# A graph layer's second neighbour product, and the norm, routing and dispatch of the mixture of experts behind it, written as one block

### Which function is being tuned?

```
# graph stage of layer 1 (z = layernorm(x), adj 2048 x 2048 of zeros and ones)
y = adj @ normalised_adjacency((adj + adj.T) / 2)        # Coefficient2 is adj too
x = x + y @ z
# mixture of layer 1: 8 experts, 2 per token, capacity 512 tokens per expert
xf = layernorm(x); logits = xf @ Wr + br
topv, topi = top_k(logits, 2); gates = softmax(topv)
rank  = number of earlier tokens that chose the same expert    # cumsum - sel
keep  = rank < 512                                             # others are dropped
table[expert, rank] = xf of that token                         # the dispatch
out   = gelu(table @ W1 + b1) @ W2 + b2, weighted by the gate, added to x at the token
```

### What was edited?

The second call of graph_product, the third norm_stats and the second route are replaced by one block, product_route.

- adjT is loaded whole into SBUF (32 KB per partition) in four transfers of 2048 rows by 512 bytes, all issued at the start, in place of 32 transfers of 128 rows by 1024 bytes. Two short transfers (router weights, bias) stand behind the first of the four.
- The product is summed one row tile b at a time: a strip of ACT is now the 128 columns of b for all 16 j (128 x 2048, two buffers), and PE makes 16 x 2 matmuls into one accumulator (three banks in turn). Tiles 0 and 1 are summed together, j by j, since z_hi and z_lo are made at that time. Their strips stand on ACT behind the casts of tiles 6 and 9.
- When tile b is summed, DVE adds it to x and takes its statistics (finish). When the last tile of a group is finished the group is normalised. The groups are now six, of 4, 4, 3, 2, 2 and 1 tiles (TAKEN).
- Each product b is cut in four quarters; slot 4b + q stands behind quarter q. Tables give the slot at which PE does a group's transposes (TURN_AT, a tile per slot), scores, turning back and ranks. Slots 64 to 70 come when the product is over. ACT walks the same slots, with the next strip ahead of them.
- DVE chooses and places group 0 in the time of tiles 6 and 7, group 1 at 10 and 11, group 2 at 12 and 13, group 3 after tile 14, groups 4 and 5 after tile 15. POOL dispatches a group when it is placed. x is written to DRAM by group.
- On each engine the tile's chain of instructions is that of route, but the cast into get_from, which nothing reads here, is gone.

```diff
+PARTS = 4
+TAKEN = [slice(0, 4), slice(4, 8), slice(8, 11), slice(11, 13), slice(13, 15), slice(15, 16)]
+TAKEN_OF = [g for g, tiles in enumerate(TAKEN) for _ in range(tiles.start, tiles.stop)]
+TURN_AT = [20, 36, 47, 55, 62, 66]
+SCORE_AT = [25, 41, 51, 58, 64, 67]
+BACK_AT = [27, 43, 53, 60, 65, 69]
+RANK_AT = [30, 46, 56, 62, 68, 70]
...
+def product_route(nc, k, adjT_dram, src, x_sb, z_hi, z_lo, W_r, b_r, xn, put_at, table, spill, tag_of):
...
+    R = 3
+    RS = 2
+    NG = len(TAKEN)
...
+        at = c.sb("at", [P, NT, N], FP8)
+        s = [c.sb(f"s{r}", [P, NT, P], F32R) for r in range(RS)]
...
+        acc = [c.ps(f"acc{r}", [P, D]) for r in range(R)]
+        xT_ps = [c.ps(f"xT_ps{u}", [P, KD, P]) for u in range(2)]
+        lgT_ps = [c.ps(f"lgT_ps{u}", [E, G, P]) for u in range(2)]
+        counts = c.ps("counts", [P, 3, NT, E])
+        lg_ps, rank_ps, total_ps = (counts[:, q] for q in range(3))
...
+            @block.sync
+            def _(sp):
+                for q in range(4):
+                    sp.dma_start(at[:, :, 512 * q:512 * q + 512],
+                                 adjT_dram[:, 512 * q:512 * q + 512].rearrange("(t p) n -> p t n", p=P)).then_inc(at_in[q], 16)
+                    if q:
+                        continue
+                    sp.dma_start(w[:], W_r.rearrange("(k p) e -> p k e", p=P)).then_inc(loaded, 16)
+                    sp.dma_start(bias[:], b_r.rearrange("(a d) -> a d", a=1).to_broadcast([P, E])).then_inc(loaded, 16)
+                for tiles in TAKEN:
+                    sp.wait_ge(finished, R + tiles.stop)
+                    sp.dma_start(spill[P * tiles.start:P * tiles.stop, :].rearrange("(t p) d -> p t d", p=P),
+                                 x_sb[:, tiles, :]).then_inc(stored, 16)
+                sp.wait_ge(stored, 16 * NG)
+            @block.gpsimd
+            def _(pool):
+                for q in range(TOPK):
+                    pool.iota(tag_of[:, q, :, 0], pattern=[[P, NT]], base=0, channel_multiplier=1,
+                              allow_small_or_imprecise_dtypes=True).then_inc(token_set, 1)
+                for g in range(NG):
+                    pool.wait_ge(placed, g + 1)
+                    dispatch(pool, xn, put_at, table, put, members(TAKEN[g]))
+                pool.wait_ge(token_set, TOPK)
+                pool.wait_ge(tagged, 1)
+                pool.wait_ge(put, SENT)
+            @block.scalar
+            def _(act):
+                def high_part(j):
+                    act.copy(z_hi[:, j, :], src[:, j, :]).then_inc(high, 1)
+                def strip(b):
+                    if b >= RS:
+                        act.wait_ge(summed, b - RS + 1)
+                    act.wait_ge(at_in[b // 4], 16)
+                    act.activation(s[b % RS][:], at[:, :, b * P:(b + 1) * P], ACT.Copy, scale=-1.0).then_inc(built, 1)
+                def take_root(g):
+                    act.wait_ge(varied, g + 1)
+                    act.activation(root[:, TAKEN[g]], var[:, TAKEN[g]], ACT.Sqrt).then_inc(rooted, 1)
+                def keep_turned(n):
+                    g = TAKEN_OF[n]
+                    act.wait_ge(turned, n + 1)
+                    if g:
+                        act.wait_ge(scored, g)
+                    act.copy(xT[:, :, n - TAKEN[g].start, :], xT_ps[n % 2][:]).then_inc(copied, 1)
+                def keep_scores(g):
+                    act.wait_ge(scored, g + 1)
+                    if g >= 2:
+                        act.wait_ge(backed, g - 1)
+                    act.copy(lgT[:, g % 2, 0:len(members(TAKEN[g])), :], lgT_ps[g % 2][:, 0:len(members(TAKEN[g])), :]).then_inc(score_kept, 1)
+                for j in range(NT):
+                    high_part(j)
+                    if j in (6, 9):
+                        strip((6, 9).index(j))
+                for at_slot in range(PARTS, RANK_AT[-1] + 1):
+                    if at_slot % PARTS == 0 and at_slot // PARTS + RS - 1 < NT:
+                        strip(at_slot // PARTS + RS - 1)
+                    for g in range(NG):
+                        n = TAKEN[g].start + at_slot - TURN_AT[g]
+                        if at_slot == PARTS * TAKEN[g].stop:
+                            take_root(g)
+                        if n in members(TAKEN[g]):
+                            keep_turned(n)
+                        if at_slot == SCORE_AT[g]:
+                            keep_scores(g)
+                act.wait_ge(gapped, 1)
+                act.activation(tail[:], gap[:], ACT.Exp).then_inc(exped, 1)
+            @block.tensor
+            def _(pe):
+                pe.sem_inc(finished, R)
+                def product(b, j):
+                    if j == 0:
+                        pe.wait_ge(built, b + 1)
+                        pe.wait_ge(finished, b + 1)
+                    lhs = s[b % RS][:, j, :]
+                    pe.matmul(acc[b % R][:], lhs, z_hi[:, j, :], start=(j == 0), stop=False)
+                    mm = pe.matmul(acc[b % R][:], lhs, z_lo[:, j, :], start=False, stop=(j == NT - 1))
+                    if j == NT - 1:
+                        mm.then_inc(summed, 1)
+                def turn(n):
+                    pe.wait_ge(normed, n + 1)
+                    if n >= 2:
+                        pe.wait_ge(copied, n - 1)
+                    for j in range(KD):
+                        mm = pe.transpose(xT_ps[n % 2][:, j, :], xn[:, n, j * P:(j + 1) * P], k.ident[:])
+                    mm.then_inc(turned, 1)
+                def score(g):
+                    pe.wait_ge(copied, TAKEN[g].stop)
+                    if g >= 2:
+                        pe.wait_ge(score_kept, g - 1)
+                    n = len(members(TAKEN[g]))
+                    for j in range(KD):
+                        mm = pe.matmul(lgT_ps[g % 2][:, 0:n, :], w[:, j, :], xT[:, j, 0:n, :], start=(j == 0), stop=(j == KD - 1))
+                    mm.then_inc(scored, 1)
+                def turn_back(g):
+                    pe.wait_ge(score_kept, g + 1)
+                    if g:
+                        pe.wait_ge(placed, g)
+                    for n in members(TAKEN[g]):
+                        mm = pe.transpose(lg_ps[:, n, :], lgT[:, g % 2, n - TAKEN[g].start, :], k.ident[0:E, 0:E])
+                    mm.then_inc(backed, 1)
+                def rank(g):
+                    pe.wait_ge(chosen_s, g + 1)
+                    tiles = TAKEN[g]
+                    pe.matmul(rank_ps[:, tiles, :], k.before[:], sel[:, tiles, :], start=True, stop=True)
+                    pe.matmul(total_ps[:, tiles, :], k.ones[:], sel[:, tiles, :], start=True, stop=True).then_inc(ranked, 1)
+                def beside(at_slot):
+                    for g in range(NG):
+                        n = TAKEN[g].start + at_slot - TURN_AT[g]
+                        if at_slot == RANK_AT[g]:
+                            rank(g)
+                        if at_slot == BACK_AT[g]:
+                            turn_back(g)
+                        if at_slot == SCORE_AT[g]:
+                            score(g)
+                        if n in members(TAKEN[g]):
+                            turn(n)
+                for j in range(NT):
+                    pe.wait_ge(low, j + 1)
+                    for b in range(2):
+                        product(b, j)
+                pe.wait_ge(loaded, 32)
+                for b in range(2, NT):
+                    for j in range(NT):
+                        product(b, j)
+                        if j % (NT // PARTS) == NT // PARTS - 1:
+                            beside(PARTS * b + j // (NT // PARTS))
+                for at_slot in range(PARTS * NT, RANK_AT[-1] + 1):
+                    beside(at_slot)
+            @block.vector
+            def _(dve):
+                ch = Chain(dve, ch_s)
...
+                def low_part(j):
+                    dve.wait_ge(high, j + 1)
+                    dve.tensor_tensor(z_lo[:, j, :], src[:, j, :], z_hi[:, j, :], ALU.subtract).then_inc(low, 1)
+                def finish(b):
+                    dve.wait_ge(summed, b + 1)
+                    dve.tensor_tensor(x_sb[:, b, :], acc[b % R][:], x_sb[:, b, :], ALU.add).then_inc(finished, 1)
+                    dve.wait_ge(finished, R + b + 1)
+                    ch.link(dve.bn_stats(bn[:, b, :], x_sb[:, b, :]))
+                    ch.link(dve.bn_aggr(mv[:, b, :], bn[:, b, :]))
+                def normalize(g):
+                    tiles = TAKEN[g]
+                    dve.tensor_scalar(var[:, tiles], mv[:, tiles, 1], EPS, None, ALU.add).then_inc(varied, 1)
+                    ch.link(dve.tensor_copy(mean[:, tiles], mv[:, tiles, 0]))
+                    dve.wait_ge(rooted, g + 1)
+                    newton_rsqrt(ch, rstd[:, tiles], root[:, tiles], var[:, tiles], tn[:, tiles])
+                    for n in members(tiles):
+                        dve.tensor_scalar(xn[:, n, :], x_sb[:, n, :], mean[:, n:n + 1], rstd[:, n:n + 1],
```

(43 more changed lines are left out.)

67 lines of the change are left out of this document (added).

### What did one profiled run look like?

How to read it: one execution, slowest core, us unless ns; L and a number is a source line. 1 busy time by engine, 2 the same in 40 slices (tenths; PEclk the granted TensorE clock), 3 DMA queues, 4 the chain that set the end, 5 groups by cost and what they waited for, 6 DMA issues and landing times. The chain is left out here.

```text
span 2267.0 us, 38807 instructions
## 1 busy us (share of the span) xinstructions
PE 1950.7 (86%) x15915; PEld 1713.4 (76%) x15915; DVE 1296.4 (57%) x1658; ACT 1086.2 (48%) x1138; POOL 412.7 (18%) x318
## 2 busy tenths in 40 slices
PE   5869999999876279999827989719999999999998
PEld 4859999999853069999825878407888888888886
DVE  7799888888466347777688021434334343343342
ACT  4699888888055135555412032115344254353441
POOL 1022222222020410000064500064011011010111
PEclk9979999999988679999968999868999999999999
DMA  6443323323200557777474411235344343443433
GB/s 242 163 143 113 92 93 104 100 72 26 98 1 1 195 194 254 256 244 247 147 240 136 139 40 35 89 116 168 96 131 125 102 134 102 125 134 97 130 90 119
DMA packets 143891, 290.89 MB, mean 128 GB/s; under 512 B 16236, under 2 KB 49132, under 8 KB 139617
## 3 DMA queue, kind: packets, MB, share of 16 engines
q1 hardware_dynamic: 129504, 256.96, 35.0%
q0 software_dynamic: 14272, 32.28, 5.4%
HBM read 227.18 MB, written 70.71 MB: 131 GB/s over the span
## 5 line engine op out<-in xcount | busy, mean ns | idle before, releaser
L811 PE MATMUL attn_acc<-heads_vals,gat_adj 128*128 128x99 bf16 x2048 | 284.0, 208 | 0.0
L1864 DVE TENSOR_TENSOR moe_w_lo<-moe_raw,moe_w_hi 128x2048 fp32r<-128x2048 f32 x64 | 146.8, 2293 | 233.4 <-ACT moe_w_hi L1821 233.4
L809 PE MATMUL attn_acc<-heads_vals,one_x 128*128 128x99 bf16 (+1 forms) x2048 | 240.0, 230 | 18.2 <-DVE one_x L723 10.9
L809 PE MATMUL attn_acc<-heads_vals,heads_mask 128*128 128x99 bf16 (+1 forms) x2048 | 238.1, 229 | 0.0
L1821 ACT CAST moe_w_hi<-moe_raw 128x2048 fp32r<-128x2048 f32 x64 | 122.2, 1910 | 222.2 <-PE moe_y_ps L1789 192.6
L684 ACT ACTIVATE heads_mask<-gat_s_row,heads_big_s 128x2048 fp8e4<-128x2048 f32 x104 | 197.8, 1988 | 32.6 <-PE attn_acc L811 32.6
L809 PEld LDWEIGHTS attn_acc<-heads_vals,one_x 128*128 128x128 fp8e4 x2048 | 197.5, 98 | 19.6 <-issue 18.2
L811 PE MATMUL attn_acc<-heads_vals,attn_below 128*128 128x99 bf16 x2048 | 204.0, 211 | 2.9 <-issue 2.9
L684 ACT ACTIVATE one_x<-gat_s_row,heads_big_s 128x2048 fp8e4<-128x2048 f32 x101 | 192.1, 1988 | 26.0 <-PE attn_acc L811 25.9
L198 PE MATMUL moe_h_ps<-moe_x_hi,moe_w_hi 128*128 128x512 f32 x512 | 200.5, 392 | 1.6 <-DVE moe_x_lo L1869 1.6
L199 PE MATMUL moe_h_ps<-moe_x_lo,moe_w_hi 128*128 128x512 f32 x512 | 200.3, 391 | 0.0
(11 more groups left out here) (300 smaller groups left out, 4665.7 us busy)
## 6 DMA issues: line engine op xcount, KB each, us to landing
moe_raw<-in_L_ffn_W_dram SPq DMA_DIRECT2D x64, 1024.0 KB, 5.2
moe_wg<-in_L_ffn_w_gate_dram SPq DMA_DIRECT2D x23, 768.0 KB, 5.8
moe_wu<-in_L_ffn_w_up_dram SPq DMA_DIRECT2D x23, 768.0 KB, 7.7
moe_wd<-in_L_ffn_w_down_dram SPq DMA_DIRECT2D x23, 768.0 KB, 9.2
gat_s_row<-s_rows SPq DMA_DIRECT2D x16, 1024.0 KB, 6.3
sym_a<-in_adj_dram SPq DMA_DIRECT2D x32, 512.0 KB, 4.0
one_seq<-sent SPq DMA_DIRECT2D x23, 512.0 KB, 3.7
back<-one_seq SPq DMA_DIRECT2D x46, 256.0 KB, 2.1
```

Source lines behind the costliest of these rows:

```text
L809: mm = pe.matmul(o[:, 0:first], mask[u][:, j, cols], both[:, 0:first], start=(j == 0 and b % 2 == 0), stop=(j == NT - 1), skip_group_check ...
L811: mm = pe.matmul(o[:, 3 * C1:6 * C1], second, both[:, 3 * C1:6 * C1], start=False, stop=(j == NT - 1), skip_group_check=True)
L1864: dve.tensor_tensor(w_lo[n % 2][:], raw[:, n % R], w_hi[n % 2][:], ALU.subtract).then_inc(w_low, 1)
```

### How long did it take before?

| | us |
|---|---|
| median of 3 runs (lowest, highest) | 2265.36 (2265.09, 2267.13) |
| profiled execution | 2268.75 |
| span of the profile (first to last instruction) | 2267.0 |
| busy in the span: PE, DVE, ACT, POOL | 1950.7, 1296.4, 1086.2, 412.7 |
| mean granted TensorE clock, of full speed | 0.942 |

### What was predicted before the run?

PE bounds the product, then POOL's 32 dispatches run unresting to 1513.27 us. Start, product and tail terms put the last issue at 1492.1, 21.2 us earlier: 2265.36 - 21.2 = 2244.2 us, range 2239 to 2254 (8 in 10).

### Did it help?

The edit saved 1.1% of the run time.

The kernel after takes 2240.21 us (median of 4 runs, 2239.1 to 2243.45), the kernel before 2265.23 us beside it (4 runs, 2261.89 to 2267.13). The ratio is 0.989, with a 95% interval of 0.9875 to 0.9904. The forecast was 2244.2 us, the range 2239 to 2254. The profiled execution went from 2268.75 to 2243.45 us and its span from 2267.0 to 2241.7: 25.3 us less, where 21.2 were forecast.

What follows compares the result with a forecast made beforehand.

Steps and rivals of the forecast that it cites:

- The mechanism: Norm, routing and dispatch: 73.5 us paid in series, of which PE needs some 27; the gain is an earlier last dispatch.
- rival B: Block start and product: short-row load lands at its lower bound (1.8 us), no bubbles (1 us); gain 24, 2241 us; chance 0.10.
- The first load: Block start: first megabyte of adjT, 2048 rows of 512 B, taken at 7 us, landing at 1323.7 (1321.9 to 1327.7).
- Strip 1, warm-up and hole: Product start: strip 1 ready 1329.6, warm-up 2.3 us, tiles 0 and 1 end 1345.9, 1.8 us buffer wait, PE resumes 1347.7.
- The product with the routing inside: From 1347.7: 14 tiles 100.8 us, routing 22.8, waits 1.7, bubbles 1; product ends at 1474.0.
- the rival of bubbles at every turn: Product: each of 27 routing jobs costs PE 0.33 us twice, 18 us in place of 1; gain 4, 2261 us; chance 0.20.
- The strip uncovered: Product: PE stops at each tile for ACT's strip, 32 us at full price, 11 us slower, 2276 us; rival, chance 0.06.
- The tail: After the product: the last groups' norm, choosing, placing and dispatch; last issue ends 18.1 us after tile 15, at 1492.1.
- From the dispatch to the experts: Behind the last dispatch: the 5.34 us to the experts' block and all behind it taken as unchanged.
- the rival of a gain taken back behind: Experts' start: dispatch ends earlier but moe_x lands no earlier against the start; gain 0, 2265 us; chance 0.02.
- The experts' first matmuls: Experts' block: PE at half clock in the first matmul either way, after an idle stretch; counted as unchanged.
- block's start: Start of the changed block, with the last block's barrier: taken at about 1316.7 us.

### Why was the prediction right, step by step?

The mechanism was the one named, and its sum, 21.2 us, fell 4.1 short of the profile's 25.3. The median of 2240.21 us lies 4.0 below the forecast and 1.2 above the lower end of the range. It is close to the 2241 of rival B (the load near its lower bound, no bubbles), which had a chance of 0.10, and both of B's conditions came true in the main; they are about 2 of the 4.1 us. Where the difference lies:

- *The first load* was mis-sized. Taken at 7 us, it took 5.67 us from the block's start to strip 0: 1.3 us better, near the bound that goes by bytes and not by the row count. The rule of the Trainium skill that the prediction set against its own value (DMA: Bandwidth & Descriptors, Specifications: 512 B as the smallest piece at line rate) was nearer: 30 ns for 512 B against 26 in long rows.
- *Strip 1, warm-up and hole* held. Strip, three casts and strip took 5.3 us (5.9 said), tiles 0 and 1 took 16.1 us (16.3), the hole was 1.59 us (1.8). PE resumed at 1345.83 for 1347.7.
- *The product with the routing inside* took 124.7 us to its end at 1470.5; 126.3 had been given. Less the 0.74 us that PE waited at the rank of group 1 (1.4 said) it is 123.9 us, for 123.6 of tiles and routing: the work was sized right, and bubbles are 0.3 us at most, with 99.26 busy us in 100. The only gap of PE in that stretch is this wait. So nothing is left of the rival of bubbles at every turn, the one with the highest chance. The row against it, an inner stretch with per-tile waits and no gap, should have had more weight.
- *The strip uncovered* did not happen: only the two waits at the start have ACT's strip as their releaser, and ACT waited 46.7 us for PE in the product, not PE for ACT.
- *The tail* was 19.0 us for 18.1. Its order was as written: place(4), then the turning back of group 5 that waits for it, then place(5). At the product's end 22 dispatches had been issued and not the 26 of the prediction; group 3's four followed at once, as its own text on place(3) implies, and cost nothing. These rows of PE and, below, DVE show the chain:

```profile
1477.09 1.04 PE L1813 MATMUL prod_lgT_ps<-prod_xT,prod_w 128*8 128x128 f32 x8 [0.67 <-ACT prod_xT L1759]
1478.07 0.18 PE L1827 MATMUL prod_counts<-prod_sel,all_before 128*128 128x16 bf16 x1
...
1481.40 0.20 PE L1821 MATMUL prod_counts<-all_ident,prod_lgT 8*128 8x8 f32 x1 [3.12 <-DVE all_put_at L1928]
1483.02 0.19 PE L1827 MATMUL prod_counts<-prod_sel,all_before 128*128 128x8 bf16 x1 [1.42 <-DVE prod_sel L1903]
```

```profile
1477.07 0.17 DVE L1903 TENSOR_TENSOR prod_sel<-prod_hot 128x16 bf16<-128x16 f32 x1
...
1481.08 0.17 DVE L1928 CAST all_put_at<-prod_far 128x4 uint32<-128x4 f32 x1
...
1485.82 0.17 DVE L1928 CAST all_put_at<-prod_far 128x2 uint32<-128x2 f32 x1
```

What sets the last dispatch is place(4), which ends 10.8 us behind the product (10.3 said), POOL's start 0.8 us later (0.4 said), and then six dispatches in a row. The wait of 3.12 us is long but off this path: place(5) ends at 1485.99, 1.2 us before POOL comes to it. On the path is the rank of group 4, whose choices were ready at 1477.24 and which PE took up at 1478.07, behind group 5's scores; no run put it ahead of them. The low clock (0.81 granted over the tail) began 11.6 us behind the product, when PE had little left to do there.

- *From the dispatch to the experts* it was said that nothing changes, and 23.84 us for 23.88 bears that out. So the rival of a gain taken back behind is refuted as well.
- *The experts' first matmuls* are the step that was left out: "PE is at half clock in the experts' first matmul either way" is true and was taken to mean no difference. It was 7 matmuls at half clock after and 14 before, 0.43 against 0.23 us each, 1.4 us. That the change brings this is not shown: there is one profile of the kernel before, and edits far ahead of this block gave anything from 6 to 14. So this part of the gain may be luck. What such a matmul costs, the table gives: from the first expert matmul to the span's end it is 729.9 us with 14 of them, 728.4 to 728.7 with 6 to 8, 727.2 with none.

In sum, against the forecast: block's start -0.40, load 1.33, strip 1, tiles 0 and 1 and hole 0.94, the product with the routing 1.64, tail -0.86, experts 1.42 (and 0.04 ahead of them): 4.11 us. The term with the largest error of its own is that of waits and bubbles inside the product, the one left out altogether is the experts' clock.

### What carries over to other kernels?

A stretch in which one engine works alone behind another is worth most when it is put under a stage that a third engine bounds: here 22 of 32 dispatches cost nothing once the ranks were available during the product, and what stayed was set by the latency of the last small groups up to the placing of group 4, and by POOL for the six dispatches behind it. When work is moved behind a stage, the order of the queue counts as much as the amount: each group's rank behind the next group's scores cost 10 us, with the clock that fell meanwhile. Small savings ahead of a sparse stretch should be checked behind it, since the clock can take them back; in the one kernel where PE was kept busy through every wait, the short ones too, it held. And a long wait is worth removing only if it lies on the path to the last dispatch: the longest of the tail did not.
